# Waiting for each adjacency gather to land before the next one is issued

**Profiler page.** The page is one execution under the profiler, slowest core; times in us unless marked ns, Lnnn a source line. Parts: engine busy times, 40 slices in busy tenths (PEclk is TensorE's granted clock), DMA queues, the critical chain, the costliest instruction groups (busy, mean ns, idle before and its releaser), DMA issues.

```text
span 216.6 us, 3043 instructions
## 1 busy us (share of the span) xinstructions
PE 187.3 (86%) x887; PEld 86.1 (40%) x887; DVE 141.5 (65%) x359; ACT 85.9 (40%) x133; POOL 92.5 (43%) x100
## 2 busy tenths in 40 slices
PE   0007999999999999997777999899999999999980
PEld 0002444443444444442724445344444444444430
DVE  7789865999989788479426274665344343895342
ACT  6025775678769651741001320413121221364223
POOL 5777777787777777778753600001000000000000
PEclk9999999999999999999679799999999999999997
DMA  4999999997009996600001840001860000043112
GB/s 129 389 331 373 360 313 343 399 393 213 1 22 294 310 328 220 244 8 0 0 3 45 246 164 0 5 0 50 284 233 0 0 0 3 23 173 145 48 48 76
DMA packets 15758, 33.65 MB, mean 155 GB/s; under 512 B 3897, under 2 KB 4023, under 8 KB 15743
## 3 DMA queue, kind: packets, MB, share of 16 engines
q1 hardware_dynamic: 12526, 30.73, 41.5%
q0 software_dynamic: 3216, 2.74, 4.7%
HBM read 24.87 MB, written 8.60 MB: 155 GB/s over the span
## 4 chain that ended last, share of the span: by engine, by line
PE 41%; POOL 38%; issue 12%; DVE 4%; DMA 2%; ACT 1%; DVEq 1%; SPq 0%; POOLq 0%
POOL kept L501 38%; PE ps L706 13%; PE ps L718 11%; PE ps L774 8%; PE ps L831 4%; PE ps L946 2%; DMA kept<-in_adj_t,at_idx 1%; PE ps L820 1%; ACT xs L695 1%; DMA raw<-in_pairs 1%; DVE m_new L1328 1%; PE ps L921 1%; PE ps L825 1%; PE ps L869 0%; DVEq L421 0%
## 5 line engine op out<-in xcount | busy, mean ns | idle before, releaser
L501 POOL DMA_INDIRECT kept<-in_adj_t,at_idx x79 | 82.4, 1043 | 25.4 <-issue 23.8
L742 PE MATMUL ps<-terms,at 128*128 (+1 forms) x242 | 55.3, 391 | 2.4 <-DVE terms L1048 2.4
L742 PEld LDWEIGHTS ps<-terms,at 128*128 (+1 forms) x242 | 24.0, 100 | 33.5 <-issue 3.5
L774 PE MATMUL ps<-terms,bm 128*128 128x512 f16 x132 | 31.4, 392 | 0.0
L742 PE MATMUL ps<-terms,bm 128*128 (+1 forms) x110 | 23.9, 379 | 0.0
L706 PE MATMUL ps<-stage,at 128*128 128x512 f16 x96 | 22.0, 379 | 0.0
L774 PEld LDWEIGHTS ps<-terms,bm 128*128 128x128 f16 x132 | 13.0, 101 | 15.5 <-issue 2.2
L718 PE MATMUL ps<-stage,at 128*128 128x512 f16 x80 | 18.1, 379 | 0.0
L1553 DVE TENSOR_TENSOR u<-u,ps 128x512 f32<-128x512 f32 x11 | 7.5, 687 | 14.6 <-PE ps L946 14.6
L646 ACT ACTIVATE u<-ps 128x512 f32<-128x512 f32 x10 | 5.5, 601 | 28.7 <-PE ps L774 24.6
L742 PEld LDWEIGHTS ps<-terms,bm 128*128 (+1 forms) x110 | 10.7, 98 | 13.0
(11 more groups left out here) (226 smaller groups left out, 248.3 us busy)
## 6 DMA issues: line engine op xcount, KB each, us to landing
work<-in_adj SPq DMA_DIRECT2D x6, 677.0 KB, 13.5
bm<-in_adj_t SPq DMA_DIRECT2D x5, 677.0 KB, 16.4
u<-in_adj_t SPq DMA_DIRECT2D x4, 677.0 KB, 11.1
stage<-in_adj SPq DMA_DIRECT2D x4, 677.0 KB, 8.7
u_rows<-u SPq DMA_DIRECT2D x10, 257.5 KB
x_rows<-xs SPq DMA_DIRECT2D x10, 256.0 KB
xs<-x_rows SPq DMA_DIRECT2D x10, 256.0 KB
out<-xs SPq DMA_DIRECT2D x10, 256.0 KB
```

Source lines behind the costliest of these rows:

```text
L501: pool.indirect_dma_start(out=kept[:, c:c + 1], out_offset=None, in_=adj_flat, in_offset=bass.IndirectOffsetOnAxis(ap=at_idx[:, c:c + 1], ...
L742: m = pe.matmul(ps[:, bank_of(i), :], matrix[:, bass.ds(k, 1), i * P:(i + 1) * P].rearrange("p o n -> p (o n)"), terms[:, s, bass.ds(k, 1) ...
L774: m = pe.matmul(ps[:, bx_bank(i), :], bm[:, k, i * P:(i + 1) * P], terms[:, s, k, :], start=(k == 0 and s == 0), stop=(k == C - 1 and s == 1))
```

**Timings so far.**

| What | Value |
|---|---|
| time, median of 3 (lowest, highest) | 219.2 us (216.73, 221.07) |
| profiled execution: time, span | 218.55 us, 216.6 us |
| PE, DVE, ACT, POOL busy | 187.3, 141.5, 85.9, 92.5 us |
| gathers of line 501: count, busy, idle before them | 79, 82.4 us, 25.4 us (issue 23.8) |
| chain of waits: PE, POOL, issue | 41%, 38%, 12% |
| DMA busy in tenths, 40 slices of the span | 4999999997009996600001840001860000043112 |

**Computes.**

```python
sub = rel_pair_index[:, 0]                       # 10000 pairs, of nodes below 1500
obj = rel_pair_index[:, 1]
q = (inst_feature[sub] @ Wq.T + bq).reshape(-1, HEADS, DK)
k = (inst_feature[obj] @ Wk.T + bk).reshape(-1, HEADS, DK)
att = ((q * k).sum(-1) / np.sqrt(DK)).T
scores = jnp.zeros((HEADS, n, n)).at[:, sub, obj].set(att)
scores = jnp.where(mask[None], -jnp.inf, scores)   # mask = (adj == 0)
scores = scores.at[:, di, di].set(1e-07)
attn = jax.nn.softmax(scores, axis=2)
x = _layernorm(x + (attn.sum(axis=0) / HEADS) @ x)
adj1 = (adj + adj.T) * 0.5 + eye                   # then scaled by the roots of its row sums
x = _layernorm(x + (1e-08 * ones) @ adj_scaled @ x)  # _L1_gnn_ref; the kernel has Coefficient2 = adj
```

**Change tried.** After each gather GpSimd waits until the semaphore of that group shows that this gather has landed (16 counts each). All else stays.

```diff
             for (lo, hi), landed_in in zip(KEPT, kept_in):
                 for c in range(lo, hi):
                     pool.indirect_dma_start(out=kept[:, c:c + 1], out_offset=None, in_=adj_flat,
                                             in_offset=bass.IndirectOffsetOnAxis(ap=at_idx[:, c:c + 1], axis=0)).then_inc(landed_in, 16)
+                    pool.wait_ge(landed_in, 16 * (c - lo + 1))
             pool.wait_ge(xt_lo, C)
```

**Effect.** New time over old: 1.6735, so slower.

| What | before | after |
|---|---|---|
| time, median of 10 (lowest, highest) | 218.91 us (216.24, 221.07) | 364.9 us (361.52, 367.47) |
| ratio (95% interval) | | 1.6735 (1.6636 to 1.6834) |
| profiled execution: time, span | 218.55, 216.6 us | 360.88, 358.9 us |
| last landing of `kept` | 112.0 us | 253.35 us |
| from there to the end of the span | 104.6 us | 105.5 us |

The ratio is taken from the fast runs of each kernel (those within 1.5% of its fastest), so it lies a little above the quotient of the medians, 1.667. By it the kernel is slower by 67%. Of the 142.3 us that the span grew, 141.3 lie ahead of the last landing and 0.9 behind it (rounded).

A forecast was written before the change was run, and what follows sets the result against it. GpSimd's 79 gathers were taken to bound the kernel up to 112 us; exposed landings would end them near 262 us, so 219 + 150 = 369 us, with clock loss and quicker lone landings as small opposite corrections; range 345 to 392.

The forecast's parts named there:

- The gathers set the time at this point, so the delay falls whole on the path: GpSimd's 79 gathers, last landing at 112.0 us: attention and last products can't start without them, so all 150 us delay counts.
- Beside the loads and stores a gather costs 5.7 + 0.3 us; 17 have landed by 92 us: GpSimd's gathers beside heavy traffic: 6.0 us each; 8 land by 51 us, 5 more by 66, 4 more by 92.
- The other 62 need 2.75 us each: GpSimd's gathers after 92 us, DMA engines idle: 62 x 2.75 = 170 us, ending near 262 us instead of 112.
- A few microseconds for TensorE's clock: Where TensorE restarts after idling: a lower granted clock adds a few microseconds.
- a few us less for lone landings: GpSimd's gathers: a few microseconds less if landing alone is quicker than landing in a queue.
- The strongest way to no slowdown: GpSimd's gathers: landings mostly queue; a lone one lands within the 1.24 us period, time stays 219 us; same 0.01.
- The weaker form: GpSimd's gathers beside traffic: landings near 2.4 us give 330 us; no chance of its own given.

**Why the prediction was right, and which of its terms was off.**

The forecast was 369 us with a range of 345 to 392; the kernel took 364.9 us. The main cause is the exposed landing: with one gather under way a period is a whole landing and a gap, 2.62 us beside idle DMA engines and about 6 us beside the loads of the adjacency (eight gathers took 4.40 to 53.32 us), where before a period was 1.24 us of issue with several landings overlapped. This moved the last landing from 112.0 to 253.35 us, 141.3 of the 142.3 us that the span grew.

- *The gathers set the time at this point, so the delay falls whole on the path.* Right. VectorE waits for the last group in both kernels and starts on it 0.02 to 0.03 us after it lands; from there to the end the kernel takes 104.6 us before and 105.5 after.
- *Beside the loads and stores a gather costs 5.7 + 0.3 us; 17 have landed by 92 us.* Right for the loads: the median landing from 4 to 30 us is 5.6 us, the gap 0.26. The stores from 66 to 92 us were priced by the same 5.7 us, which no row showed for them; there the median was 4.0 us (2.3 to 7.6, six gathers). The 17 landed by 92 us came out exactly, in part by luck: 7, 5 and 5 landed by 51 us, from there to 66 and from there to 92 us, where 8, 5 and 4 were reckoned. The landing of the kernel before was read with several gathers in flight and could be used for a single one, since beside the loads it hardly differs with their number (5.7 and 5.6 us).
- *The other 62 need 2.75 us each.* This term was too large: it is 2.62 (91.16 to 253.35 us, 62 periods). The one landing read from the kernel before, 2.35 us, was right and so was the sum of 2.65 with its gap; rounding it up to 2.75 put 62 * 0.13 = 8 us too much on the delay, most of the distance between 150 forecast and 141.3 measured.
- *A few microseconds for TensorE's clock.* Too large for this pair of profiles: 0.9 us in all behind the last landing. In the sum of 369 us it was set off against a few us less for lone landings, which came to little too (5.6 us in place of 5.7, 2.3 in place of 2.35), so neither moved the forecast. The mean granted clock fell from 0.969 to 0.787, but it fell to 0.55 in the 148 us in which TensorE had 16 us of work, and there the chain of waits runs through the gathers and not through TensorE.
- *The strongest way to no slowdown: landings are mostly queueing, and a lone gather lands within 1.24 us.* Ruled out: lone gathers took 2.2 us at the least. The weaker form, lone gathers at 2.4 us beside the traffic and 330 us in all, is ruled out by the 5.6.

That the wait itself is not the cost was shown by a kernel in which GpSimd executes as many waits on a condition long met: 216.92 to 221.25 us in four runs beside 218.3 to 222.54 before, with the same 23.8 us of gaps between the gathers. With the wait moved one gather back, so that two are under way, the kernel took 264.7 us (one run), and with five under way 225.1 us (1.028 times before, 1.019 to 1.037): the loss falls with the number in flight. With the wait behind the first 16 gathers alone it took 280.8 us (one run), because those 16 expose the long landings and GpSimd, whose issuing fills its time afterwards, can't catch up.

What the profile counts as busy for a gather, 0.94 us, ends long before its data is there: in the last gather before, 1.41 us before the landing. The Trainium skill says the same of these instructions ("Perfetto Trace Analysis", section "DMA Instruction — SWDGE (GPSIMD)"): the profiler's end is the end of descriptor generation, not of the movement of data. This trace agrees in so far as the landing came 1.41 us behind that end; what GpSimd does in the 0.94 us no run here shows.

A lone gather of 512 bytes landed in 2.3 us (median) beside idle DMA engines. The Trainium skill ("DMA: Bandwidth & Descriptors", section "Anatomy of one DMA — SWDGE (gpsimd) path") puts a fixed cost of about 2.0 us on a transfer issued from GpSimd, whatever its size; the measured 2.3 is near it, and the 5.6 us beside the loads is far above it, so here the figure fits the quiet engines only.

**What to carry to other kernels.**

For a small transfer, the busy time on the issuing engine is its price only while others overlap it; once something waits for it, its price is the time from issue to landing, and that is read in the stretch where it runs, quiet or loaded. Where a wait between transfers is needed, let as many be in flight as issue periods fit into a landing (here 5.6 / 1.24, near five): two in flight left 44 us of the loss, five left 5. Ahead of such a change, look for whether the issuing engine has slack in the stretch: GpSimd had none, so even 16 waits could not be caught up.

**What the runs showed of the hardware that was not expected.**

The landing time beside the loads hardly depends on how many gathers are under way. For those issued from 4 to 30 us the median was 5.6 us with one, 5.8 with two, 5.9 with five and 5.7 with no limit; so there it is a latency that is shared by overlapping, not a queue of gathers. With the DMA engines idle it was 2.3, 2.4 and 2.5 us with one, two and five allowed, but at 1.25 us for each issue only about two can be under way there. Beside the stores (66 to 92 us) the medians were 4.0, 5.0 and 5.5 us with one, two and five (6, 9 and 18 gathers, 2.3 to 8.1 us); the traffic changes within that stretch, and whether the number under way counts there stays open.

The clock of TensorE behind the last landing did not follow the length of the idling before it. The changed kernel had waited longest, and in the one with the waits long met the gathers ran as before. Granted clock behind the last landing, and time from there to the end:

| Kernel | first 6 us | next 10 us | to the end |
|---|---|---|---|
| before | 1.00 | 0.83 | 104.6 us |
| changed | 0.66 | 0.83 | 105.5 us |
| waits long met | 0.50 | 0.70 | 107.0 us |
| two gathers under way | 0.96 | 0.51 | 107.7 us |
| five gathers under way | 0.65 | 0.83 | 105.9 us |
| waits behind 16 gathers | 0.96 | 0.51 | 107.6 us |

With the clock at 0.51 two bias products took 2.00 us together, where before the change they took 1.05. So up to some 3 us of these differences are TensorE's clock and not the gathers. Each row is one execution, and executions of one kernel differ as much: the kernel with the waits long met took 216.92 us in another one, at a mean granted clock of 0.979, and 221.25 us in the one of the table, at 0.947. So the differences can't be put down to the kernels, and what decides the clock was not tried.
